# Third long cross attention: three context buffers, keys stacked two pairs of heads at a time, early maxima for two pairs

## The chip, the cores and the metric

The kernel runs on 1 core of one Trainium2 chip. The metric is device time in microseconds (us). Before the change it is 7869.26 us, the median of 3 runs (7866.73 to 7894.56).

## The reference, cut to what matters

A decoder of four layers runs over 32 batch items of 100 tokens with width 128. Each layer has a self attention, a cross attention and a feed-forward block. Three of the four cross attentions are "long": the queries of an item meet all 1444 rows of its context.

```
q = x @ Wq + bq ; k = ctx @ Wk + bk ; v = ctx @ Wv + bv      # split in H heads of 128 / H
a = softmax(q k^T / sqrt(128 / H)) over the 1444 context rows (layer 1: masked)
x = x + (a v) @ Wo + bo
```

Layers 0 and 1 have H = 16 heads of 8 features. The cross attention inside layer 3's decoder block has H = 8 heads of 16 features, and it is the third long one.

## The kernel before

All three long cross attentions are one function, `cross_attention`, called as `s1x` (layer 0), `s4x` (layer 1, masked) and `s10x` (layer 3). It works on one batch item at a time, and the work on one item is cut in NE steps. The queries and keys are each split in three bf16 parts, and six products of parts (`TERMS`) are stacked along the rows of TensorE. That makes 48 rows for a head of 8 features, so two heads fit (X = 2), and 96 rows for a head of 16, so one fits (X = 1). P is the number of head pairs (X = 2) or of single heads (X = 1, where the code still says `pair`): 8 in either case. NE is 24 for `s1x` and `s4x`, and 12 for `s10x`.

In step g of item t TensorE does first the "ring units" of the step, then the scores of the step (`scores`, L758, 8 matmuls into one of two score buffers), then in every second step the products with the values of two steps (`values`, L776). ScalarE takes the exponential of the scores (L896). A ring unit is a matmul into one of three PSUM banks and a reader on another engine:

- `m` (L705): scores of one third of the keys, of which VectorE takes the maximum (L977). They serve the shift of a later item's softmax. With n = 1 they are those of the next item, with n = 2 those of the item after it: these are the early maxima, of the first AHEAD pairs.
- `K` (L712): keys of item t + 3 from the context; ScalarE copies them out with the bias (L829).
- `V` (L717): values of item t + 1 from the context; ScalarE copies them out (L838).
- `s` (L721): the shift of item t + 1, turned; ScalarE copies it to `shiftT` (L843).
- `Z`, `z`, `O`: the output of item t - 1.

`slots` writes out by hand which units stand in which step; `AT` gives the steps of all but `m`. In `s10x`, K stands in steps 6, 7 and 8, V in steps 2, 4 and 5, and s in step 10. Steps 0 to 8 hold 21 maxima of the next item (pairs 1 to 7), steps 9, 10 and 11 one early maximum each (pair 0).

The keys take a long way: after K, ScalarE rounds them (`head`, L814, after step 9's exponential), GpSimd subtracts (L914), ScalarE rounds the rest (`mid`, L818, after step 11's), GpSimd subtracts again (L917). SyncE then writes six terms to DRAM (`put_parts`, L587) and reads them back stacked (`stack_keys`, L596) into one of two buffers `kst`. A `quad` is a fourth of the heads of `s1x` and `s4x`, and half of those of `s10x`; the last quad can be read back only when the item that used the buffer is through with its scores, the others when its first steps are.

SyncE issues all DMAs of the stage in one order. In `body` for item b: the last quad of b + 1, the copy of its queries (L618), `put_parts` for b + 2, its queries (L608), the context of b + 3 (`load_ctx`, L568, behind a wait for V of step b, since there are two buffers `ctx`), the other quads of b + 2, and the shift of b + 1 (`place_shift`, L614). TensorE waits for the context at the first K, for a quad at its first maximum, and for the shift at the scores of step 0. START is the list of units before item 0.

Of the kernel before, what the change touches and what calls it, by code (L numbers as in the profile page):

```python
# [21 lines left out]
B, S, D = 32, 100, 128  # L22
# [4 lines left out]
S2 = 1444  # L27
# [401 lines left out]
def cross_attention(nc, name, G, I, acc, src, H, wq, bq, wk, bk, wv, bv, wo, bo, masked):  # L429
# [19 lines left out]
    NE = H * NCH // 8  # L449
    NQ = H // 4  # L450
    PQ = 4 // X
    NP = 4
    assert X == 2 or not masked
    AHEAD = 3 if X == 2 else 1
    TURN = (P - AHEAD) * NE // P - (0 if X == 2 else 1)
    AT = {"Z": 3, "z": 5, "O": 7, "s": TURN + 5, "V": (2, 4, 6), "K": (12, 13, 14), "head": 16, "mid": 21} if X == 2 else \
         {"Z": 3, "z": 4, "O": 5, "s": TURN + 1, "V": (2, 4, 5), "K": (6, 7, 8), "head": 9, "mid": 11}
# [5 lines left out]
    def slots(t):  # L463

        out = [[] for _ in range(NE)]
        if t <= B - 2:
            own = max_units(1, range(AHEAD, P))
            for g in range(TURN):
                out[g] += own[len(own) * g // TURN:len(own) * (g + 1) // TURN]
            out[AT["s"]].append((("s",), "act"))  # L470
            for n, g in enumerate(AT["V"]):
                out[g].append((("V", n), "act"))
        if t <= B - 3:
            more = max_units(2, range(AHEAD))
            for g in range(TURN, NE):
                n = g - TURN
                out[g] = more[len(more) * n // (NE - TURN):len(more) * (n + 1) // (NE - TURN)] + out[g]
        if t <= B - 4:
            for n, g in enumerate(AT["K"]):
                out[g].append((("K", n), "act"))  # L480
        if t >= 1:
            out[AT["Z"]].append((("Z",), "dve"))
            out[AT["z"]].append((("z",), "act"))
            out[AT["O"]].append((("O",), "dve"))
        return out
# [9 lines left out]
    with Stage(nc, name) as st:  # L495
# [7 lines left out]
        qst = [st.sb(f"qst{j}", [128, P, S], BF16) for j in range(2)]  # L503
        qpart = [st.sb(f"q{n}", [128, TOK], BF16) for n in range(3)]
        qrest = [st.sb(f"qrest{j}", [128, GT]) for j in range(2)]
        ctx = [st.sb(f"ctx{j}", [128, S2]) for j in range(2)]
        k = st.sb("k", [128, S2])
        krest = st.sb("krest", [128, S2])
        kpart = [st.sb(f"k{n}", [128, NCH * KC], BF16) for n in range(3)]
# [29 lines left out]
        ctx_in = [st.sem(f"ctx_in{j}") for j in range(2)]  # L539
        kst_in = [[st.sem(f"kst_in{j}{n}") for n in range(NQ)] for j in range(2)]  # L540
# [17 lines left out]
        def loaded(b, j, n=1):  # L558

            return 8 * n * (b - j) + 16 * n  # L560

        def rows(x, n):
            return slice(64 * x, 64 * x + n)

        @block.sync
        def _(sp):
            def load_ctx(b, j):
                sp.dma_start(ctx[j][:, :], I["ctxT"][b]).then_inc(ctx_in[j], 16)  # L568

            def load_mask(b):  # L570
                after(sp, maskb_done, b)
# [8 lines left out]
            def put_parts(b, j):  # L580

                sp.wait_ge(k_low, b + 1)
                if b >= 2:
                    for quad in range(NQ):
                        sp.wait_ge(kst_in[j][quad], loaded(b - 2, j, X))
# [3 lines left out]
            def stack_keys(b, j, quad):  # L589

                if quad == 0:
                    sp.wait_ge(k_out, 96 * (b + 1))
                terms = G["k_dram"][j].rearrange("t (f h) n -> (t f) (h n)", h=H)
                for x in range(X):
                    at = (x * P + PQ * quad) * NCH * KC
                    sp.dma_start(kst[j][rows(x, RQ), PQ * quad:PQ * (quad + 1), :].rearrange("r p n -> r (p n)"),  # L596
                                 terms[:, at:at + PQ * NCH * KC]).then_inc(kst_in[j][quad], 16)

            def put_queries(half):
                cols = slice(half * TOK // 2, (half + 1) * TOK // 2)  # L600
# [31 lines left out]
            sp.wait_ge(cleared, CLEARS)  # L632
            sp.wait_ge(filled, FILLS)
            put_parts(0, 0)
            for quad in range(NQ):
                stack_keys(0, 0, quad)
            sp.wait_ge(qmax_in[0], loaded(0, 0, X))
            copy_queries(0, 0)
            stack_queries(1, 1)
            sp.wait_ge(ring_full, plan.get(-1, ("V", 2), "full"))  # L640
            load_ctx(2, 0)
            sp.wait_ge(pads_set, PADS)
            put_parts(1, 1)
            for quad in range(NQ - 1):
                stack_keys(1, 1, quad)
            if masked:
                load_mask(1)
                load_maskT(1)
# [4 lines left out]
            def body(b, j):  # L653

                if b <= B - 2:
                    after(sp, sc_full, b * NE)
                    stack_keys(b + 1, 1 - j, NQ - 1)
                    sp.wait_ge(qmax_in[1 - j], loaded(b + 1, 1 - j, X))
                    copy_queries(b + 1, 1 - j)
                if b <= B - 3:  # L660
                    put_parts(b + 2, j)
                    sp.wait_ge(qst_in[j], loaded(b, j, X))
                    sp.wait_ge(shift_step, 6 * (b + 1))
                    stack_queries(b + 2, j)
                    if masked:
                        load_maskT(b + 2)
                if b <= B - 4:
                    sp.wait_ge(ring_full, plan.get(b, ("V", 2), "full"))
                    load_ctx(b + 3, 1 - j)
                if b <= B - 3:  # L670
                    for quad in range(NQ - 1):
# [12 lines left out]
        def _(pe):  # L684
# [5 lines left out]
            def ring_unit(t, j, unit):  # L690

                bank = ring[plan.get(t, unit, "bank")]
                freed_by = plan.get(t, unit, "freed_by")
                if freed_by is not None:
                    pe.wait_ge(READ[freed_by[0]], freed_by[1])
                kind = unit[0]
                if kind == "m":
                    _, n, pair, x, sg = unit
                    b, bj = t + n, j if n == 2 else 1 - j
                    at, w = SEGS[sg]  # L700
                    if sg == 0 and x == 0 and pair == 0:
                        pe.wait_ge(qmax_in[bj], loaded(b, bj, X))
                    if sg == 0 and x == 0 and pair % PQ == 0:
                        pe.wait_ge(kst_in[bj][pair // PQ], loaded(b, bj, X))
                    m = nc.tensor.matmul(bank[0:S, 0:w], qmax[bj][rows(x, RQ), pair, :], kst[bj][rows(x, RQ), pair, at:at + w],  # L705
                                         start=True, stop=True)
                elif kind in ("K", "K0", "K1"):
                    b, bj = (t + 3, 1 - j) if kind == "K" else (int(kind[1]), int(kind[1]))
                    if unit[1] == 0:
                        pe.wait_ge(ctx_in[bj], loaded(b, bj))  # L710
                    at, w = SEGS[unit[1]]
                    m = nc.tensor.matmul(bank[:, 0:w], wk_sb[:, :], ctx[bj][:, at:at + w], start=True, stop=True)  # L712
                elif kind == "V":
                    for c in range(4):
                        cc = unit[1] * 4 + c
                        w = KC if cc < NCH - 1 else LAST
                        m = nc.tensor.matmul(bank[0:w, c * D:(c + 1) * D], ctx[1 - j][:, cc * KC:cc * KC + w], wv_sb[:, :],  # L717
                                             start=True, stop=True)
                elif kind == "s":
                    pe.wait_ge(shift_step, 6 * (t + 2))  # L720
                    m = nc.tensor.transpose(bank[:, 0:S // 2].bitcast(BF16), spart_all[:, :], G["ident_bf"][0:S, 0:S])  # L721
                elif kind == "Z":
                    pe.wait_ge(zraw_done, t)
                    for quad in range(H // 4):
                        m = nc.tensor.transpose(bank[0:S, quad * 128:(quad + 1) * 128], zraw[:, quad * S:(quad + 1) * S], G["ident"][:, :])
                elif kind == "z":
                    pe.wait_ge(z_step, 2 * t)
                    m = nc.tensor.transpose(bank[:, 0:S], z[:, :], G["ident"][0:S, 0:S])
                elif kind == "O":
                    pe.wait_ge(ring_act, plan.get(t, ("z",), "read"))  # L730
                    m = nc.tensor.matmul(bank[:, 0:S], wo_sb[:, :], zT[:, :], start=True, stop=True)
                m.then_inc(ring_full, 1)
# [2104 lines left out]
```

## Time and profile before

| | us |
|---|---|
| median of 3 runs | 7869.26 |
| profiled execution | 7881.51 |
| its span | 7879.7 |
| TensorE matmuls busy | 6686.8 (85%) |
| VectorE busy | 4501.1 (57%) |
| ScalarE busy | 3936.3 (50%) |
| GpSimd busy | 1381.5 (18%) |
| mean granted TensorE clock | 0.899 of full |

A matmul that waits its turn in TensorE's pipeline counts as busy, so 85% is no measure of how close TensorE is to its limit. The profile gives each group of instructions with the idle time of its engine just before it and what ended that idle time. Times in the timeline are from the start of the span.

### The profile page before, as it was taken

The page shows a single profiled execution, that of the slowest core. Times are in us where ns is not written, and L with a number is a line of the kernel's source. Part 1 is how long each engine was busy: PE and PEld are TensorE (multiplying, and loading weights), DVE is VectorE, ACT ScalarE, POOL GpSimd, SP SyncE. Part 2 cuts the span into 40 slices and gives each one's busy share as a digit, 9 for nine tenths or more (in the row PEclk, how much of TensorE's full clock was granted, in tenths as well). Part 3 has the DMA queues.
Part 4 walks back from the last instruction along what each step waited for, and adds up shares of the span by engine and source line. Part 5 has one row for each costly group of instructions (what it writes and reads, how often), then busy time and mean ns, then how long its engine had stood idle before and what let it go on. Part 6 is the DMA issues. An engine that isn't in the chain of part 4 may idle for free. (4 is left out here: it accounts for less than half of the span.)

```text
span 7879.7 us, 190136 instructions
## 1 busy us (share of the span) xinstructions
PE 6686.8 (85%) x74861; PEld 4111.4 (52%) x74861; DVE 4501.1 (57%) x10642; ACT 3936.3 (50%) x9411; POOL 1381.5 (18%) x922
## 2 busy tenths in 40 slices
PE   7979999997989799999988987787669866777787
PEld 4535555664446366666654445454445534555542
DVE  5758888873456577777753335534437634555531
ACT  4745666662146466666643336542227624555531
POOL 1221111110012234334410002200002202112100
PEclk9988999998999899999989997798559977889886
DMA  0015555540000355555510000052110006666600
GB/s 23 1 58 163 159 153 152 165 130 20 0 11 1 90 156 153 146 157 158 155 43 27 0 6 0 0 183 77 45 41 2 1 30 202 177 177 183 181 27 12
DMA packets 287037, 682.90 MB, mean 87 GB/s; under 512 B 113657, under 2 KB 153078, under 8 KB 279374
## 3 DMA queue, kind: packets, MB, share of 16 engines
q1 hardware_dynamic: 286286, 672.33, 29.6%
q8 instruction: 539, 8.83, 0.5%
q14 instruction: 212, 1.74, 0.1%
HBM read 413.78 MB, written 242.88 MB: 83 GB/s over the span
## 5 line engine op out<-in xcount | busy, mean ns | idle before, releaser
L974 DVE CUSTOM_DVE_ANT_0 s4x_junk<-s4x_ps_ring,s4x_maskb 100x482 f32<-100x482 f32 (+1 forms) x1536 | 929.1, 656 | 332.3 <-PE s4x_ps_ring L705 314.8
L977 DVE TENSOR_REDUCE s1x_seg_max<-s1x_ps_ring 100x1 f32<-100x482 f32 (+1 forms) x1536 | 915.0, 651 | 236.9 <-PE s1x_ps_ring L705 212.6
L896 ACT ACTIVATE s4x_p<-s4x_ps_sc 128x800 f32<-128x800 f32 x768 | 637.0, 837 | 230.3 <-PE s4x_ps_sc L758 229.1
L977 DVE TENSOR_REDUCE s10x_seg_max<-s10x_ps_ring 100x1 f32<-100x482 f32 (+1 forms) x768 | 467.1, 653 | 475.1 <-PE s10x_ps_ring L705 465.6
L896 ACT ACTIVATE s1x_p<-s1x_ps_sc 128x800 f32<-128x800 f32 x768 | 629.7, 836 | 142.4 <-PE s1x_ps_sc L758 137.0
L705 PE MATMUL s1x_ps_ring<-s1x_kst,s1x_qmax 48*100 48x482 bf16 (+1 forms) x1536 | 444.8, 408 | 96.3 <-DVE s1x_seg_max L977 74.7
L705 PE MATMUL s4x_ps_ring<-s4x_kst,s4x_qmax 48*100 48x482 bf16 (+1 forms) x1536 | 412.7, 400 | 33.3 <-DMA s4x_kst<-k_parts 15.9
L371 DVE TENSOR_TENSOR s5f_hid<-s5f_acted,s5f_ps_wt 128x400 f32<-128x400 f32 x288 | 163.9, 571 | 329.4 <-ACT s5f_acted L348 217.9
L776 PE MATMUL s1x_ps_zps<-s1x_p,s1x_v 128*32 128x100 f32 x12288 | 348.7, 254 | 1.7 <-issue 1.6
L776 PE MATMUL s4x_ps_zps<-s4x_p,s4x_v 128*32 128x100 f32 x12288 | 344.5, 252 | 2.0 <-issue 2.0
L758 PE MATMUL s1x_ps_sc<-s1x_qst,s1x_kst 51*128 51x100 bf16 x6144 | 336.2, 207 | 1.6 <-ACT s1x_p L896 1.3
L348 ACT ACTIVATE s5f_acted<-s5f_ps_gate,s5f_b 128x400 f32<-128x400 f32 x288 | 171.1, 594 | 313.7 <-PE s5f_ps_gate L309 311.6
L896 ACT ACTIVATE s10x_p<-s10x_ps_sc 128x800 f32<-128x800 f32 x384 | 309.3, 830 | 23.3 <-PE s10x_ps_sc L758 15.0
L758 PE MATMUL s4x_ps_sc<-s4x_qst,s4x_kst 51*128 51x100 bf16 x6144 | 318.6, 204 | 0.0
L758 PEld LDWEIGHTS s4x_ps_sc<-s4x_qst,s4x_kst 51*128 51x128 bf16 x6144 | 264.0, 94 | 101.9 <-issue 0.2
L750 PE MATMUL s4x_ps_sc<-s4x_maskbT,ident_bf 64*128 64x400 bf16 x1536 | 314.9, 336 | 0.0
L750 PE MATMUL s4x_ps_sc<-s4x_maskbS,s4x_swap 64*128 64x400 bf16 x1536 | 307.9, 328 | 0.0
L758 PEld LDWEIGHTS s1x_ps_sc<-s1x_qst,s1x_kst 51*128 51x128 bf16 x6144 | 230.1, 98 | 124.1 <-issue 56.3
L705 PEld LDWEIGHTS s1x_ps_ring<-s1x_kst,s1x_qmax 48*100 48x100 bf16 x1536 | 143.2, 121 | 264.9 <-DVE s1x_seg_max L977 178.0
L776 PEld LDWEIGHTS s1x_ps_zps<-s1x_p,s1x_v 128*32 128x32 f32 x12288 | 261.9, 110 | 34.3 <-issue 2.7
L712 PE MATMUL s10x_ps_ring<-s10x_ctx,s10x_wk 128*128 128x482 f32 (+1 forms) x192 | 142.8, 843 | 161.2 <-DMA s10x_ctx<-in_ctxT 151.3
L705 PE MATMUL s10x_ps_ring<-s10x_kst,s10x_qmax 96*100 96x482 bf16 (+1 forms) x768 | 254.9, 408 | 27.4 <-DMA s10x_kst<-k_parts 25.3
(668 smaller groups left out, 14750.9 us busy)
## 6 DMA issues: line engine op xcount, KB each, us to landing
k_parts<-s1x_k SPq DMA_DIRECT2D x192, 384.0 KB, 4.9
s1x_kst<-k_parts SPq DMA_DIRECT2D x256, 288.0 KB, 4.9
k_parts<-s4x_k SPq DMA_DIRECT2D x192, 384.0 KB, 5.3
s4x_kst<-k_parts SPq DMA_DIRECT2D x256, 288.0 KB, 5.0
k_parts<-s10x_k SPq DMA_DIRECT2D x192, 384.0 KB, 4.1
s10x_kst<-k_parts SPq DMA_DIRECT2D x64, 1152.0 KB, 7.4
s7xa_ctx<-in_ctx SPq DMA_DIRECT2D x32, 768.0 KB, 4.3
s1x_ctx<-in_ctxT SPq DMA_DIRECT2D x32, 722.0 KB, 5.0
```

Of the source, the lines that this page charges most:

```text
L348: i = nc.scalar.activation(acted[u % 2][:, :], gate_ps[u % 2][:, 0:GT], ACT.Gelu_apprx_tanh, bias=b1_sb[:, u:u + 1])
L371: nc.vector.tensor_tensor(hid[j][:, :], src[:, :], wt_ps[e % 2][:, 0:GT], ALU.mult).then_inc(hid_ready, 1)
L705: m = nc.tensor.matmul(bank[0:S, 0:w], qmax[bj][rows(x, RQ), pair, :], kst[bj][rows(x, RQ), pair, at:at + w], start=True, stop=True)
L712: m = nc.tensor.matmul(bank[:, 0:w], wk_sb[:, :], ctx[bj][:, at:at + w], start=True, stop=True)
L750: nc.tensor.matmul(dst, pick[at, :], tile, start=(y == 0), stop=False, skip_group_check=True)
L758: m = nc.tensor.matmul(sc[g % 2][:, y, slot * S:(slot + 1) * S], kst[j][rows(x, RS), pair, c * KC:(c + 1) * KC], qst[j][rows(x, RS), pair, ...
L776: m = nc.tensor.matmul(zps[32 * n:32 * n + 32, quad * S:(quad + 1) * S], v1_all[j][:, at:at + 32], tile, start=(c == 0), stop=(c == NCH - 1))
L896: nc.scalar.activation(p[g % NP][:, :, :], sc[g % 2][:, :, 0:4 * S], ACT.Exp, scale=scale).then_inc(exp_done, 1)
L974: nc.vector.tensor_tensor_reduce(junk[((3 * pair + sg) * X + x) % 2][:, 0:w], bank[0:S, 0:w], maskb[bj][:, at:at + w], 1.0, -3.0e38, ALU.a ...
L977: nc.vector.tensor_reduce(top, bank[0:S, 0:w], AX.X, ALU.max).then_inc(ring_dve, 1)
```

## The change

In all three stages there are three context buffers, and the load of item b + 3 is issued at the start of item b, behind the last part of the keys and ahead of the copy of the queries and of `put_parts`. It waits for V of step b - 1. The context of item 2 is loaded at the start with the first two. The keys are stacked in NPART = 4 parts of two pairs. For `s1x` and `s4x` that is the quad as before; in `s10x` each of two quads becomes two parts, with a semaphore each. In `s10x` AHEAD is 2 and no more 1: TURN falls from 9 to 8, so 18 maxima stand in steps 0 to 7 and none in step 8, `s` moves to step 9, and six early maxima stand in steps 9 to 11, two in each, behind what else the step has.

```diff
-    AHEAD = 3 if X == 2 else 1
+    NPART = P // 2
+    early_parts = range(NPART - PQ // 2)
+    late_parts = range(NPART - PQ // 2, NPART)
+    AHEAD = 3 if X == 2 else 2
...
-            for g in range(TURN, NE):
-                n = g - TURN
-                out[g] = more[len(more) * n // (NE - TURN):len(more) * (n + 1) // (NE - TURN)] + out[g]
+            first = TURN if X == 2 else TURN + 1
+            for g in range(first, NE):
+                n = g - first
+                part = more[len(more) * n // (NE - first):len(more) * (n + 1) // (NE - first)]
+                out[g] = part + out[g] if X == 2 else out[g] + part
...
-        ctx = [st.sb(f"ctx{j}", [128, S2]) for j in range(2)]
+        ctx = [st.sb(f"ctx{j}", [128, S2]) for j in range(3)]
...
-            def load_ctx(b, j):
-                sp.dma_start(ctx[j][:, :], I["ctxT"][b]).then_inc(ctx_in[j], 16)
+            def load_ctx(b):
+                if b >= 3:
+                    sp.wait_ge(ring_full, plan.get(b - 4, ("V", 2), "full"))
+                sp.dma_start(ctx[b % 3][:, :], I["ctxT"][b]).then_inc(ctx_in[b % 3], 16)
...
-                    at = (x * P + PQ * quad) * NCH * KC
-                    sp.dma_start(kst[j][rows(x, RQ), PQ * quad:PQ * (quad + 1), :].rearrange("r p n -> r (p n)"),
-                                 terms[:, at:at + PQ * NCH * KC]).then_inc(kst_in[j][quad], 16)
+                    at = (x * P + 2 * part) * NCH * KC
+                    sp.dma_start(kst[j][rows(x, RQ), 2 * part:2 * part + 2, :].rearrange("r p n -> r (p n)"),
+                                 terms[:, at:at + 2 * NCH * KC]).then_inc(kst_in[j][part], 16)
...
-            load_ctx(0, 0)
-            load_ctx(1, 1)
+            for b in range(3):
+                load_ctx(b)
...
                 if b <= B - 2:
                     after(sp, sc_full, b * NE)
-                    stack_keys(b + 1, 1 - j, NQ - 1)
+                    for part in late_parts:
+                        stack_keys(b + 1, 1 - j, part)
+                    if b <= B - 4:
+                        load_ctx(b + 3)
                     sp.wait_ge(qmax_in[1 - j], loaded(b + 1, 1 - j, X))
                     copy_queries(b + 1, 1 - j)
...
-                if b <= B - 4:
-                    sp.wait_ge(ring_full, plan.get(b, ("V", 2), "full"))
-                    load_ctx(b + 3, 1 - j)
                 if b <= B - 3:
-                    for quad in range(NQ - 1):
-                        sp.wait_ge(sc_full, b * NE + 6 * (quad + 1))
-                        stack_keys(b + 2, j, quad)
+                    for part in early_parts:
+                        sp.wait_ge(sc_full, b * NE + 6 * (2 * part // PQ + 1))
+                        stack_keys(b + 2, j, part)
...
-                    if sg == 0 and x == 0 and pair % PQ == 0:
-                        pe.wait_ge(kst_in[bj][pair // PQ], loaded(b, bj, X))
+                    if sg == 0 and x == 0 and pair % 2 == 0:
+                        pe.wait_ge(kst_in[bj][pair // 2], loaded(b, bj, X))
```

The matmuls of K and V read `ctx[b % 3]` and `ctx[(t + 1) % 3]` in the same way.

## Rows read from the trace of the kernel before

**Rows 1.** Windows: us, busy us and count per engine, granted clock, DMA share, GB/s.

```profile
545.00:1810.00 1265.00, 1139.32 (x21201) 725.50 (x21202) 984.77 (x1852) 834.39 (x1169) 193.30 (x66) 0.96 0.55 153
2680.00:4070.00 1390.00, 1340.49 (x24271) 866.69 (x24271) 1009.46 (x3378) 871.51 (x1169) 524.75 (x162) 0.98 0.55 149
6545.00:7516.00 971.00, 757.93 (x10546) 510.16 (x10545) 498.69 (x1006) 486.71 (x724) 169.67 (x58) 0.89 0.62 181
```

**Rows 2.** Waits, 6545 to 7516 us: total us, times, longest.

```profile
PE s10x_ps_ring L712 <- DMA s10x_ctx<-in_ctxT: 150.1, 29, 6.5
PE s10x_ps_sc L758 <- DMA s10x_qst<-s10x_shiftT: 34.5, 29, 1.4
PE s10x_ps_ring L705 <- DMA s10x_kst<-k_parts: 4.6, 3, 4.2
```

**Rows 3.** Groups by shape, same stretch: busy us, mean ns, idle before.

```profile
L712 PE MATMUL s10x_ps_ring<-s10x_ctx,s10x_wk 128*128 128x482 f32 x116 | 101.3, 973 | 150.1 <-DMA s10x_ctx<-in_ctxT 150.1
```

**Rows 4.** Timeline of SyncE's DMA issues: start, duration, line, count.

```profile
6578.56 0.78 SPq L614 DMA_DIRECT2D s10x_qst<-s10x_shiftT  x1
...
6900.28 0.41 SPq L596 DMA_DIRECT2D s10x_kst<-k_parts  x1
...
6906.86 4.72 SPq L587 DMA_DIRECT2D k_parts<-s10x_k  x6
...
6912.62 1.16 SPq L568 DMA_DIRECT2D s10x_ctx<-in_ctxT  x1
6916.08 0.32 SPq L596 DMA_DIRECT2D s10x_kst<-k_parts  x1
...
7443.64 0.78 SPq L614 DMA_DIRECT2D s10x_qst<-s10x_shiftT  x1
```

**Rows 5.** Timeline of TensorE through one item: start, duration, line, count, idle before.

```profile
6901.47 0.53 PE L758 MATMUL s10x_ps_sc<-s10x_qst,s10x_kst 99*128 99x100 bf16 x8 [1.18 <-DMA s10x_qst<-s10x_shiftT]
...
6918.52 1.95 PE L712 MATMUL s10x_ps_ring<-s10x_ctx,s10x_wk 128*128 128x482 f32 x2 [4.00 <-DMA s10x_ctx<-in_ctxT]
...
6921.73 1.81 PE L712 MATMUL s10x_ps_ring<-s10x_ctx,s10x_wk 128*128 128x482 f32 x2
...
6926.00 1.07 PE L712 MATMUL s10x_ps_ring<-s10x_ctx,s10x_wk 128*128 128x480 f32 x2 [0.34 <-DVE s10x_seg_max L977]
...
6927.27 0.37 PE L705 MATMUL s10x_ps_ring<-s10x_kst,s10x_qmax 96*100 96x482 bf16 x1
...
6932.67 0.53 PE L758 MATMUL s10x_ps_sc<-s10x_qst,s10x_kst 99*128 99x100 bf16 x8 [1.19 <-DMA s10x_qst<-s10x_shiftT]
```

**Rows 6.** Windows of one us in that item, columns as in rows 1.

```profile
6905.00:6906.00 1.00, 1.00 (x16) 0.99 (x15) 0.76 (x2) 0.57 (x3) 1.00 (x1) 1.00 0.99 247
...
6917.00:6918.00 1.00, 0.00 (x0) 0.00 (x0) 0.00 (x0) 0.00 (x0) 0.00 (x0) 0.50 1.11 272
```

**Rows 7.** DMA issues: count, KB each, median us from issue to landing.

```profile
s10x_kst<-k_parts SPq DMA_DIRECT2D x61, 1152.0 KB, 7.4
...
s10x_ctx<-in_ctxT SPq DMA_DIRECT2D x29, 722.0 KB, 6.7
```

**Rows 8.** DMA issues of the first long stage, from the page.

```profile
s1x_kst<-k_parts SPq DMA_DIRECT2D x256, 288.0 KB, 4.9
```

**Rows 9.** Timeline of the last item that stacks keys, all engines.

```profile
7483.69 4.29 SPq L587 DMA_DIRECT2D k_parts<-s10x_k  x6
...
7491.71 0.32 SPq L596 DMA_DIRECT2D s10x_kst<-k_parts  x1
...
7498.68 0.61 PE L705 MATMUL s10x_ps_ring<-s10x_kst,s10x_qmax 96*100 96x482 bf16 x1 [4.20 <-DMA s10x_kst<-k_parts]
```

**Rows 10.** SyncE's own waits, 620 to 1760 us.

```profile
SPq L568 <- PE s1x_ps_ring L717: 90.6, 29, 11.3
```

**Rows 11.** Timeline of TensorE before the first item of the third stage.

```profile
6521.14 6.60 PE L705 MATMUL s10x_ps_ring<-s10x_kst,s10x_qmax 96*100 96x482 bf16 x12 [20.66 <-DMA s10x_kst<-k_parts]
6529.01 5.15 PE L712 MATMUL s10x_ps_ring<-s10x_ctx,s10x_wk 128*128 128x482 f32 x6 [1.27 <-DMA s10x_ctx<-in_ctxT]
```

More of the change, by code:

```diff
@@ L538, in cross_attention @@
         ring_full, ring_dve, ring_act = (st.sem(n) for n in ("ring_full", "ring_dve", "ring_act"))
-        ctx_in = [st.sem(f"ctx_in{j}") for j in range(2)]
-        kst_in = [[st.sem(f"kst_in{j}{n}") for n in range(NQ)] for j in range(2)]
+        ctx_in = [st.sem(f"ctx_in{j}") for j in range(3)]
+        kst_in = [[st.sem(f"kst_in{j}{n}") for n in range(NPART)] for j in range(2)]
         qmax_in, qst_in = ([st.sem(f"{n}{j}") for j in range(2)] for n in ("qmax_in", "qst_in"))
@@ L583, in put_parts, with stack_keys @@
                 if b >= 2:
-                    for quad in range(NQ):
-                        sp.wait_ge(kst_in[j][quad], loaded(b - 2, j, X))
+                    for part in range(NPART):
+                        sp.wait_ge(kst_in[j][part], loaded(b - 2, j, X))
                 for t, (_, pk) in enumerate(TERMS):
                     sp.dma_start(G["k_dram"][j, t], kpart[pk][:, :]).then_inc(k_out, 16)
-            def stack_keys(b, j, quad):
-                if quad == 0:
+            def stack_keys(b, j, part):
+                if part == 0:
                     sp.wait_ge(k_out, 96 * (b + 1))
@@ L634, in _ @@
             put_parts(0, 0)
-            for quad in range(NQ):
-                stack_keys(0, 0, quad)
+            for part in range(NPART):
+                stack_keys(0, 0, part)
             sp.wait_ge(qmax_in[0], loaded(0, 0, X))
@@ L639, in _ @@
             stack_queries(1, 1)
-            sp.wait_ge(ring_full, plan.get(-1, ("V", 2), "full"))
-            load_ctx(2, 0)
             sp.wait_ge(pads_set, PADS)
             put_parts(1, 1)
-            for quad in range(NQ - 1):
-                stack_keys(1, 1, quad)
+            for part in early_parts:
+                stack_keys(1, 1, part)
             if masked:
@@ L666, in body @@
                         load_maskT(b + 2)
-                if b <= B - 4:
-                    sp.wait_ge(ring_full, plan.get(b, ("V", 2), "full"))
-                    load_ctx(b + 3, 1 - j)
                 if b <= B - 3:
-                    for quad in range(NQ - 1):
-                        sp.wait_ge(sc_full, b * NE + 6 * (quad + 1))
-                        stack_keys(b + 2, j, quad)
+                    for part in early_parts:
+                        sp.wait_ge(sc_full, b * NE + 6 * (2 * part // PQ + 1))
+                        stack_keys(b + 2, j, part)
                 if masked and b <= B - 4:
@@ L707, in ring_unit @@
                 elif kind in ("K", "K0", "K1"):
-                    b, bj = (t + 3, 1 - j) if kind == "K" else (int(kind[1]), int(kind[1]))
+                    b = t + 3 if kind == "K" else int(kind[1])
                     if unit[1] == 0:
-                        pe.wait_ge(ctx_in[bj], loaded(b, bj))
+                        pe.wait_ge(ctx_in[b % 3], 16 * (b // 3 + 1))
                     at, w = SEGS[unit[1]]
-                    m = nc.tensor.matmul(bank[:, 0:w], wk_sb[:, :], ctx[bj][:, at:at + w], start=True, stop=True)
+                    m = nc.tensor.matmul(bank[:, 0:w], wk_sb[:, :], ctx[b % 3][:, at:at + w], start=True, stop=True)
                 elif kind == "V":
@@ L716, in ring_unit @@
                         w = KC if cc < NCH - 1 else LAST
-                        m = nc.tensor.matmul(bank[0:w, c * D:(c + 1) * D], ctx[1 - j][:, cc * KC:cc * KC + w], wv_sb[:, :],
+                        m = nc.tensor.matmul(bank[0:w, c * D:(c + 1) * D], ctx[(t + 1) % 3][:, cc * KC:cc * KC + w], wv_sb[:, :],
                                              start=True, stop=True)
```

## The prediction

> **What bounds the kernel now.** The diff touches one function in three stages, so the stages come first, as windows. In `s1x` and `s4x` TensorE is busy 90% and 96% of the time at a clock of 0.96 and 0.98. In the item loop of `s10x` it is busy 78% at 0.89 [rows 1]. The list of waits for that loop says where the rest is: 150.1 us in 29 waits for the context, 5.18 us each, and 34.5 us in 29 waits for the shift, 1.19 us each. The keys from DRAM are waited for only three times, 4.6 us in all [rows 2]. VectorE (498.69 us in 971) and ScalarE (486.71) are half idle there [rows 1], so neither is the bound.
>
> The timeline of SyncE gives the period. The shift is placed once an item; from 6578.56 to 7443.64 lie 27 periods, 32.04 us each [rows 4]. TensorE's timeline shows one of the shorter ones, 31.20 us from the scores of step 0 (6901.47, called t0 below) to the next ones (6932.67) [rows 5]. In it the context is issued at 6912.62, behind the six writes of the keys [rows 4], and TensorE stands still 4.00 us for it and resumes at 6918.52 [rows 5]. While it stands the granted clock drops from 2.4 to 1.2 GHz (0.50 in the slice at 6917) [rows 6], and the first K matmuls behind the wait run at that clock: the pair at 6921.73 lasts 1.81 us, the last one, at 6926.00, 1.07 us [rows 5]. The group's mean of 973 ns a matmul says that this is so in nearly every item [rows 3]. So the wait costs twice, once as idle time and once as slow matmuls.
>
> How much is the second part? A mean clock of 0.89 over 971 us [rows 1], between 0.5 and 1, is 0.22 x 971 = 214 us at 1.2 GHz, or 7.1 us an item over 30. About 1.6 us of that is idle (6917 to 6918.52) [rows 5, 6]. The other 5.5 us do work that full clock does in about 2.8; I take 2.7 us lost an item.
>
> **The change, part by part.**
>
> *Context loaded at the start of the item.* It lands some 7 us after issue (6.7 median [rows 7]), and its first reader comes 17.05 us after t0 (6918.52 - 6901.47), 13 without the wait [rows 5]. The wait goes: 5.18 us of idle time and 2.7 us of slow clock, 7.9 us an item.
>
> *`s` one step earlier, maxima done one step earlier.* The shift is copied out and issued in step 9 or 10. The wait was 1.19 us [rows 2]. Steps 9 to 11 last 5.40 us from the first maximum to the next t0, that wait included [rows 5], so 1.4 us a step: one step earlier is enough, and 1.19 us goes. If the DMA has to queue behind the keys, up to 1.19 stays.
>
> *Units moved.* The number of maxima per item stays 24. Three move from steps 0 to 8 to steps 9 to 11; One lasts 0.37 us on TensorE and overlaps its neighbours [rows 5]; I take 0.2, so 0.6 us leaves the one stretch and enters the other. VectorE's 16.6 us an item (498.69 over 30) [rows 1] are at most 0.69 for each of 24 readings; six fill 4.1 of the 5 us that steps 9 to 11 will last (5.40 - 1.19 + 0.6 + `s`), so they hide.
>
> *TensorE alone* would then need 32.04 - 5.18 - 2.7 - 1.19 = 22.97 us; with 0.2 for a step that VectorE holds up, 23.2 us an item.
>
> *What is late next: the keys' round trip.* This is a loop through two items that the context wait hid. Its legs:
> 1. From the first early maximum of step 9 to `put_parts`: step 9's exponential must be done before `head`, then `head`, GpSimd, `mid`, GpSimd. `put_parts` starts at 6906.86, t0 + 5.4; the step 9 that it follows is one period before 6927.27, at 6896.07: 10.8 us [rows 4, 5]. Ahead of step 9's scores stand now `s` and one more maximum, 0.4 us: 11.2 us.
> 2. From `put_parts` to the read-back: 6906.86 to 6916.08, 9.2 us [rows 4], with the context issued in between; 7483.69 to 7491.71, 8.0 us, where none is [rows 9]. Now the context stands ahead of the writes in the same queue. The late keys keep the engines busy till about 6906.8 (still 247 GB/s at 6905 [rows 6]); 722 KB more at 240 GB/s is 3.1 us. The writes were not ready before t0 + 5.4 and start moving about 1 us later, so they are held up 1.3 to 3.1 us and at best 0. Leg: 8.0 to 11.1; I take 9.3.
> 3. From the read-back's issue to landing: 7.0 us for the 1152 KB of a quad (7491.71 to 7498.68) [rows 9]. Pairs 0 and 1, which is all that steps 9 to 11 read, are now the first half. The bounds are 3.5 (all of it scales) and 7.0 (the halves land together). 288 KB land in 4.9 us in `s1x` [rows 8], though two are issued as a pair. I take 5.0.
>
> Sum: 11.2 + 9.3 + 5.0 = 25.5 us, more than TensorE's 23.2. So the keys set the period: TensorE waits about 2.3 us before step 9's maxima, less than the 4.00 us in which the clock was seen to fall. The bounds: 11.2 + 8.0 + 3.5 = 22.7 (then TensorE binds) and 11.2 + 11.1 + 7.0 = 29.3.
>
> *The other side of the split.* The late quad (pairs 4 to 7) becomes two parts too. Pair 4 is needed at step 3 in place of 4, at about t0 + 4.5; the quad was issued at t0 - 1.2 and moving till t0 + 5.3 [rows 4, 6], and its first half is through by about t0 + 3. Nothing. If the halves landed together, 1 us an item; that stays within the range. SyncE's two more issues of some 0.35 us each are ahead of waits. Behind `put_parts`, SyncE no longer waits for V before it stacks; that frees `k_out`'s wait alone.
>
> The Trainium skill (DMA: Bandwidth & Descriptors, Anatomy of one DMA) gives a transfer about 2.0 us fixed plus its bytes over 436 GB/s, and in its section Bandwidth advises 1 MiB or more per DMA, which speaks against cutting 1152 KB in halves. By that formula the half is an estimated 3.4 us and the whole 4.7; the trace has 7.0 for the whole, so the measurement decides. With 3.4 in leg 3 the sum would be 23.9.
>
> *`s1x` and `s4x`.* There the parts are the quads as before. SyncE's wait of 90.6 us for V [rows 10] ends nothing that TensorE waits for: no context wait is in the TensorE column there. The DMAs are at 0.55 share [rows 1], so a context 10 us earlier fits. Cost 0 +- 3 us a stage; a context ahead of the writes could delay early keys by 3 us, but they are read only in step 15 of 24.
>
> *Ends.* Before item 0 of `s10x` TensorE waits 20.66 us for a whole quad and 1.27 for the context of item 2 [rows 11]; a half lands some 2 us earlier, the 1.27 goes, and three more maxima cost 3 x 0.57. In item 29 the wait of 4.20 us [rows 9] shrinks by 2 to 3. With the two other starts: 6 us gained.
>
> *Sum.* (32.04 - 25.5) x 29 = 190 us, plus 6, is 196 us. The profiled execution took 7881.5 us (span 7879.7), 12.3 above the median of the runs. 7881.5 - 196 = 7685.5, less 12.3: **7673 us**.
>
> **The rivals.**
>
> *B, TensorE binds.* The keys land before step 9 (legs 2 and 3 at their low ends). Period 23.2: 8.84 x 29 = 256, plus 6: 7607 us. For it: the late keys can now be issued up to 1 us earlier, since the shift no longer stands before them late. Against it: item 29, without a context in the queue and without K, landed its quad 15.0 us after `put_parts` (7483.69 to 7498.68), and 4.20 us late [rows 9].
>
> *C, the wait only moves.* The halves land together and the context holds up the writes in full: 29.3 us an item. TensorE then waits some 6 us before step 9 and works at 1.2 GHz behind it. 2.7 x 29 = 79, plus 6: 7784 us. For it: all DMAs share one queue. Against it: rows 8.
>
> *D, slower.* Each half of the keys costs the engines as much as the whole did, since the runs in DRAM and in each row are half as long. With x us a piece the late parts end at t0 - 1 + 2x, the context 3 later, the writes 7 later, part 0 x later, and step 9 to t0 is 5: the period is 14 + 3x. At x = 7 it is 35 us, (35 - 32.04) x 29 = 86 us slower: 7955 us. It decides from x = 6.0; a half is 3.5 by scaling. 4.9 for 288 KB, latency included [rows 8], is against it.
>
> *E, no effect.* The 5.18 us was never the context but something that ends at the same time. The slice at 6917 has every engine at 0.00 and only DMA at work [rows 6], so hardly.
>
> **How the numbers follow.** A measurement of this kernel tells 0.5% (39 us) from no change. Mine, with a period of 24.3 to 27: 0.52, its own range 7630 to 7713. B 0.22, C 0.19, D 0.04, E 0.03. Faster: 0.52 + 0.22 + 0.19 = 0.93; same 0.03; slower 0.04. The range from 7600 to 7790 takes in B and C, and leaves out D, E and tails.
>
> **What would show it.** The wait L712 <- `ctx` gone from the list, and L712's mean near 560 ns; the wait L758 <- `shiftT` gone; a new wait L705 <- `kst` of 1.5 to 3 us in some 29 items at step 9, with the clock mostly at 1.0 through it; `put_parts` to the next `kst` issue near 9.3 us; the distance between two shifts near 25.5 us; `s1x` and `s4x` within 3 us of before. Mine is wrong if that wait is under 0.5 us or above 3.5, if the clock falls behind it, or if `s1x` or `s4x` move by over 5 us.

## The result and the profile after

The changed kernel takes 7682.17 us, the median of 4 runs (7676.11 to 7685.23); the kernel before takes 7871.1 on the same chip. The ratio is 0.9753, with a 95% interval of 0.9733 to 0.9773. The forecast was 7673 in a range of 7600 to 7790. The profiled execution took 7685.2 us, 196.3 less than that of before.

The windows of the changed kernel, with the columns of [rows 1]:

```profile
545.00:1805.00 1260.00, 1136.13 (x21203) 723.86 (x21204) 984.82 (x1849) 834.39 (x1169) 193.27 (x66) 0.96 0.55 153
...
6540.00:7326.00 786.00, 711.62 (x10543) 501.74 (x10543) 496.04 (x1007) 487.52 (x723) 171.35 (x59) 0.96 0.74 223
```

The item loop of `s10x` went from 971 us to 786, with the same work in it; TensorE's busy share went from 78% to 91%, its clock from 0.89 to 0.96, the DMA share from 0.62 to 0.74. From the first scores of item 0 to those of the last item it is 979.1 us before and 793.2 after, 186.0 less. The stretch from the first projection of `s10x` to item 0 is 5.6 shorter, `s1x` 4.7 and `s4x` 2.4.

The list of waits in that window (total us, times, longest) answers [rows 2]:

```profile
PE s10x_ps_ring L710 <- DMA s10x_kst<-k_parts: 53.7, 28, 3.7
...
PEld s10x_ps_ring L710 <- ACT s10x_shiftT L848: 31.4, 17, 2.3
```

Neither the context nor the shift's DMA is in it any more. In their place stands the wait for the keys, 1.92 us in each of 28 items. The last line is a wait of the weight loads of the same matmuls; where both stand, as in item 13 below (1.50 and 1.37 us), TensorE's last release is the DMA. The K matmuls run at full clock in nearly every item (min/median/max ns; 1008 was the median before):

```profile
L717 PE MATMUL s10x_ps_ring<-s10x_ctx,s10x_wk x192: 564/567/1174, 6490.3 to 7282.2; 128*128 128x482 f32 x128, 128*128 128x480 f32 x64
```

One item in the timeline of the changed kernel, all engines; it answers [rows 4, 5]:

```profile
6881.92 4.79 SPq L594 DMA_DIRECT2D k_parts<-s10x_k  x6
...
6890.81 0.92 SPq L603 DMA_DIRECT2D s10x_kst<-k_parts  x2
...
6895.62 0.78 SPq L621 DMA_DIRECT2D s10x_qst<-s10x_shiftT  x1
...
6895.83 0.58 PE L710 MATMUL s10x_ps_ring<-s10x_kst,s10x_qmax 96*100 96x482 bf16 x2 [1.37 <-DMA s10x_kst<-k_parts]
...
6899.47 0.78 SPq L603 DMA_DIRECT2D s10x_kst<-k_parts  x2
...
6900.30 0.43 SPq L575 DMA_DIRECT2D s10x_ctx<-in_ctxT  x1
...
6906.48 4.33 SPq L594 DMA_DIRECT2D k_parts<-s10x_k  x6
```

Read it as a circle: the writes at 6881.92, the read-back 8.9 us later at 6890.81, TensorE released by its first part 5.0 us later at 6895.83, the next writes 10.65 us after that at 6906.48. The late keys (6899.47) and the context (6900.30) stand in the queue ahead of those writes.

The same three legs, worked out from the timeline of each traced kernel as means over items 1 or 2 to 28, in us. "Maximum" is the first one behind the last K:

| kernel | maximum to writes | writes to read-back | read-back to maximum | period | item loop |
|---|---|---|---|---|---|
| before | 10.80 | 9.02 | 12.26 | 32.08 | 979.1 |
| changed | 10.81 | 9.89 | 5.18 | 25.83 | 793.2 |
| e1, head after step 8 | 9.09 | 11.26 | 4.96 | 25.29 | 775.1 |
| e2, early context alone | 10.72 | 10.44 | 7.20 | 28.38 | 869.6 |
| e3, keys in two quads | 10.75 | 9.79 | 7.24 | 27.78 | 856.8 |
| e4, AHEAD 1 | 10.49 | 9.65 | 5.13 | 25.27 | 781.9 |
| e5, no context traffic | 10.75 | 8.85 | 5.12 | 24.72 | 759.1 |
| e6, context late | 11.00 | 8.75 | 11.58 | 31.34 | 949.4 |
| e7, context an item further ahead | 10.83 | 8.96 | 6.27 | 26.04 | 801.9 |
| e8, e7 and head after step 8 | 9.19 | 9.09 | 6.20 | 24.48 | 751.3 |
| r9, r10 and head after step 8 | 9.81 | 9.00 | 5.11 | 23.91 | 737.7 |
| r10, e7 with the context behind the early keys | 10.75 | 8.73 | 5.26 | 24.74 | 762.5 |
| r11, two useless matmuls | 10.69 | 9.39 | 5.20 | 25.27 | 776.9 |
| r12, changed kernel again | 10.74 | 9.83 | 5.06 | 25.72 | 784.0 |

That the legs sum to the period is no evidence: they do so in any periodic kernel, and before, the last one held 4.4 us in the mean in which the keys lay ready. What shows a circle that binds is that the work at its end starts just when the wait for it is over, and that an edit to one leg moves the period by as much. In the changed kernel the first early maximum starts 0.14 us after its keys have landed, in each of items 1 to 28 (both figures are worked out from the landings in the traces). The edits to one leg follow below: e3, e5 and r10.

The period of the same kernel is 25.83 us in one trace and 25.72 in another, and its item loop 793.2 and 784.0. Differences of that size between two rows of the table show nothing by themselves.

### The profile page after: what moved, and what is told of

Its sections match the earlier page's. It is cut to its first block and busy times, and to the rows that moved or that the text cites. A ratio compares the mean times of both kernels' runs of the same rounds, so it can differ in the third digit from the quotient of the medians.

```text
span 7683.2 us, 190293 instructions
## 1 busy us (share of the span) xinstructions
PE 6630.9 (86%) x74861; PEld 4099.7 (53%) x74861; DVE 4497.2 (59%) x10642; ACT 3939.2 (51%) x9411; POOL 1382.4 (18%) x922
## 5 line engine op out<-in xcount | busy, mean ns | idle before, releaser
L781 PEld LDWEIGHTS s4x_ps_zps<-s4x_p,s4x_v 128*32 128x32 f32 x12288 | 258.6, 109 | 32.0 <-issue 0.3
```

What stands on the lines that cost most here:

```text
L781: m = nc.tensor.matmul(zps[32 * n:32 * n + 32, quad * S:(quad + 1) * S], v1_all[j][:, at:at + 32], tile, start=(c == 0), stop=(c == NCH - 1))
```

## The experiments

Each comparison is a ratio to the kernel before on the same chip. e1 to e4 share a chip, e5 to e8 another and r9 to r12 a third, so across these groups ratios are compared, not times.

**e1, the loop cut at ScalarE.**

```diff
-         {..., "K": (6, 7, 8), "head": 9, "mid": 11}
+         {..., "K": (6, 7, 8), "head": 8, "mid": 10}
```

> The changed kernel, with `head` after step 8 and `mid` after step 10 in s10x, in place of 9 and 11. Theory A (the keys' round trip sets the period: step 9's first maximum to put_parts 10.8 us, to the read-back 9.9, to the next such maximum 5.2): head no longer stands behind the wait for the keys, so the wait leaves the loop. Period falls from 25.8 us to 23.2 to 24.2, total to about 7620 us (7605 to 7640); the wait L710 <- kst shrinks to under 1 us an item. Theory B (TensorE's own work is 25.8 us an item): within 8 us of the changed kernel, 7682. Theory C (the DMA engines are full at 223 GB/s): at most 10 us off, wait for the keys stays near 1.9 us an item.

Measured: 7658.3 us, 0.9736 (0.9720 to 0.9753). The edit did its part: the first leg fell by 1.7 us and the wait for the keys halved (changed kernel 53.7):

```profile
PEld s10x_ps_sc L763 <- ACT s10x_p L901: 30.6, 54, 1.2
PE s10x_ps_ring L710 <- DMA s10x_kst<-k_parts: 29.1, 25, 3.1
```

But the second leg grew by 1.4, and the period fell by 0.5 us, not by 2. Theories B and C as I had put them, and A's number, all missed. `put_parts` now comes 3.8 us after the item's start in place of 5.2, and the read-back is issued at the same 15.1 (3.81 + 11.26; 5.19 + 9.89 before the edit). Earlier writes only stand longer behind the late keys and the context.

It is not this queue that fixes the period in most items, though. From the start of step 1's scores to that of the next item lie 24.86 to 24.89 us in 22 of 28 items, while the wait for the keys before step 9 is anything from 0.17 to 1.40 us in them. What all 22 have is a wait of step 1's scores for ScalarE, 0.3 to 0.9 us, which no kernel with `mid` after step 11 has at step 1. In one item:

```profile
6754.49 1.41 ACT L819 ACTIVATE s10x_k<-s10x_k 128x1444 bf16<-128x1444 f32 x1
...
6756.05 2.93 POOL L919 TENSOR_TENSOR s10x_krest<-s10x_k 128x1444 f32<-128x1444 f32 x1 [17.48 <-ACT s10x_k L819]
...
6759.01 1.41 ACT L823 ACTIVATE s10x_k<-s10x_krest 128x1444 bf16<-128x1444 f32 x1 [1.09 <-POOL s10x_krest L919]
...
6760.32 2.28 ACT L901 ACTIVATE s10x_p<-s10x_ps_sc 128x800 f32<-128x800 f32 x3
...
6761.20 0.53 PE L763 MATMUL s10x_ps_sc<-s10x_qst,s10x_kst 99*128 99x100 bf16 x8 [0.89 <-ACT s10x_p L901]
...
6786.07 0.53 PE L763 MATMUL s10x_ps_sc<-s10x_qst,s10x_kst 99*128 99x100 bf16 x8 [0.89 <-ACT s10x_p L901]
```

ScalarE stands still 1.09 us before `mid` (L823) for GpSimd (POOL), the exponential of step 11 stands behind `mid`, and step 1 needs its score buffer. So the edit took the keys' circle off and put another in its place: step 1 to step 8, `head`, GpSimd, `mid`, the exponential of step 11, step 1. The remaining items are longer, and in five of them the clock fell behind the wait for the keys. What the queue alone would have allowed is not shown by this run.

**e2, the early context alone.** In `s10x` two quads and AHEAD 1, as before the change:

```diff
-    NPART = P // 2
-    AHEAD = 3 if X == 2 else 2
+    PW = PQ
+    NPART = P // PW
+    AHEAD = 3 if X == 2 else 1
...
-                                 terms[:, at:at + 2 * NCH * KC]).then_inc(kst_in[j][part], 16)
+                                 terms[:, at:at + PW * NCH * KC]).then_inc(kst_in[j][part], 16)
...
```

> The kernel before with the three context buffers and the early load alone: in s10x the keys are stacked in two quads and AHEAD is 1, as before. Theory A: the context wait is replaced by a wait for the whole quad before step 9. Legs 10.8 + 9.9 + 7.2 = 27.9 us an item, with the clock down behind the longer wait 28 to 29: total 7750 us (7735 to 7790), that is 60% of the gain. Theory D (the context wait was all there was to gain): the same as the changed kernel, 7682 +- 10.

Measured: 7759.39 us, 0.9864 (0.9848 to 0.9881), period 28.38. The early context alone brings 0.0136 of the 0.0247, 55%, and D falls. A whole quad still takes 7.3 us to land:

```profile
s10x_kst<-k_parts SPq DMA_DIRECT2D x54, 1152.0 KB, 7.3
```

**e3, the changed kernel with two quads.** The edits of e2 without that of AHEAD, which stays 2.

> The changed kernel with the keys of s10x stacked in two quads of 1152 KB again (AHEAD stays 2). Theory A: only the last leg, read-back to first early maximum, grows, from 5.2 to about 7.2 us; period 27.5 to 28.5, total 7740 us (7725 to 7765). Theory E (two DMAs of 576 KB land as late as one of 1152, the split gives nothing): 7682 +- 10.

Measured: 7754.27 us, 0.9856 (0.9839 to 0.9872). Of the three legs only the last moved, from 5.18 to 7.24 us. The split in halves is worth 2.06 us of leg and 1.95 of period. TensorE stands still at another place here, at pair 4, which is the first maximum of the late quad: 2.47 us in the mean, and only 0.34 before step 9. One such wait:

```profile
6873.31 0.79 PE L711 MATMUL s10x_ps_ring<-s10x_kst,s10x_qmax 96*100 96x482 bf16 x3 [2.21 <-DMA s10x_kst<-k_parts]
```

The first early maximum still starts 0.14 us after its keys have landed, in each of 28 items, so the circle is the same one.

The Trainium skill (DMA: Bandwidth & Descriptors, Anatomy of one DMA) has a fit for DMAs issued from GpSimd, 2.0 us and the bytes over 436 GB/s. It would give an estimated 3.4 us for a half and 4.7 for a whole. Issued from SyncE here, both measured larger, 5.2 and 7.2 to the first reader.

**e4, the changed kernel with AHEAD 1.**

```diff
-    AHEAD = 3 if X == 2 else 2
+    AHEAD = 3 if X == 2 else 1
...
-            first = TURN if X == 2 else TURN + 1
+            first = TURN
...
-                out[g] = part + out[g] if X == 2 else out[g] + part
+                out[g] = part + out[g]
```

> The changed kernel with AHEAD 1 in s10x: 21 maxima in steps 0 to 8, one early one in each of steps 9 to 11, s in step 10. Theory A: the first leg stays 10.7 to 10.8 us, so the period stays near 25.8; the wait for the shift comes back (some 1.2 us an item) but off the loop, save that the late keys are issued later and so the writes land later. Total 7682 to 7710 us. Theory F (moving s and the maxima gives the 1.19 us an item of the shift wait in full): 7717 us or more.

Measured: 7661.75 us, 0.9739 (0.9723 to 0.9756). The shift's wait is back, and the kernel is no slower for it: its time lies under A's range of 7682 to 7710 and its ratio under the changed kernel's 0.9753, though the intervals overlap.

```profile
PEld s10x_ps_sc L763 <- DMA s10x_qst<-s10x_shiftT: 36.1, 28, 1.7
PE s10x_ps_ring L710 <- DMA s10x_kst<-k_parts: 25.8, 25, 4.4
PE s10x_ps_sc L763 <- DMA s10x_qst<-s10x_shiftT: 23.8, 27, 1.2
```

The two waits trade: 53.7 us for keys became 25.8 for keys and 23.8 for the shift. A TensorE that waits less at one place of the item waits more at the other, for it waits out a circle that runs elsewhere. F falls: early maxima for two pairs and the earlier `s` bring nothing here. They may even cost a little: with the wait in two places the clock fell in 2 of 28 items, in the changed kernel in 13 (see r11), and the period is 25.27. Against e4, e2 differs in the split alone: its last leg is 2.07 us longer, the clock falls in all 28 items, and the period is 3.1 us longer.

**e5, the context's traffic taken away.** `s10x` loads three contexts and leaves out 29; their K and V are not computed from the right rows.

```diff
-                    if b <= B - 4:
+                    if b <= B - 4 and X == 2:
                         load_ctx(b + 3)
...
-                        pe.wait_ge(ctx_in[b % 3], 16 * (b // 3 + 1))
+                        pe.wait_ge(ctx_in[b % 3], 16 * (b // 3 + 1) if X == 2 else 16)
```

> The changed kernel, in which s10x loads the context of items 0 to 2 alone and leaves the other 29 loads out (K and V of later items read one of these three; that part of the result is not computed). It measures what the context's place ahead of the writes costs. Theory A: only the leg from put_parts to the read-back shrinks, from 9.9 us to 8.0 to 8.6 (it was 8.0 where no context was in the queue); period 25.8 to 24.1-24.5, total 7640 us (7625 to 7655). Theory G (the writes take 9.9 us of themselves, or the bytes in sum bind): under 0.4 us an item, 7670 or more, or else the full 3.1 us of the transfer, 7605 or less.

Measured: 7642.6 us, 0.9710 (0.9692 to 0.9729). The total is A's, and G falls. The second leg fell from 9.89 to 8.85 us, less than A's 8.0 to 8.6, and the others stayed within 0.1; the period fell by 1.11. So the context ahead of the writes costs 1.0 us an item, a third of the 3.1 I had worked out for its bytes. That a load ahead of the writes holds them up agrees with the Trainium skill (DMA: Bandwidth & Descriptors, Queues, rings and completion order), by which each DMA engine takes the descriptors of a queue in ring order. The rest of the 3.1 us presumably passes while the writes are not ready; that was not traced.

**e6, the context back behind the queries.**

```diff
-                    if b <= B - 4:
-                        load_ctx(b + 3)
                     sp.wait_ge(qmax_in[1 - j], loaded(b + 1, 1 - j, X))
...
+                if b <= B - 4:
+                    load_ctx(b + 3)
                 if b <= B - 3:
                     for part in early_parts:
```

> The changed kernel with the context of item b + 3 issued again behind put_parts and the queries, still with three buffers, parts of two pairs and AHEAD 2. Theory A: what counts is the place in the order of issue; the context lands some 17 us after the start of the item and is waited for in step 6, 4 to 6 us an item with the clock down behind it, as before: total 7840 to 7880 us, no gain. Theory H (the third buffer, the split and the early maxima bring half or more of the gain without the early issue): 7780 us or less.

Measured: 7835.62 us, 0.9957 (0.9941 to 0.9974), 4 us under A's range; H falls. A third buffer, halves and early maxima without the early issue bring 33 us in all, and the context wait is back:

```profile
PE s10x_ps_ring L717 <- DMA s10x_ctx<-in_ctxT: 138.3, 24, 8.2
...
PE s10x_ps_ring L710 <- DMA s10x_kst<-k_parts: 0.7, 2, 0.5
```

Here the wait for the shift is gone too, 34.5 us before [rows 2]. That is about as much as the gain, but the traces do not let it be put down to that wait in full: the wait for the context grew from 5.21 to 5.73 us an item, and the period fell by 0.74 us and not by 1.19. So with the context as the bound the shift's wait was worth 0.7 us an item at most (the third buffer and the split changed with it), and with the keys as the bound nothing (e4).

**e7, the context an item further ahead.** In the place of e6, but that of item b + 4, when V of step b has freed its buffer (the context of item 3 is issued at the start):

```diff
+                if b <= B - 5:
+                    load_ctx(b + 4)
                 if b <= B - 3:
                     for part in early_parts:
```

> The changed kernel with the context issued behind put_parts and the queries again, but that of item b + 4 in place of b + 3 (with three buffers it may go in as soon as V of step b is done), so it is a whole item ahead of its reader and no longer between the late keys and the writes. Theory A: the leg put_parts to read-back falls from 9.9 to 8.5 to 9.0 us, the leg to the early maximum grows by 0 to 0.5 us because the context is still moving; period 24.8 to 25.4, total 7655 us (7645 to 7672). Theory C (bytes in sum bind): within 8 us of the changed kernel.

Measured: 7700.74 us, 0.9789 (0.9773 to 0.9806), outside A's range and above the changed kernel's 0.9753, with intervals that touch. It is no faster, at least. C's number missed too. The second leg fell by 0.93 as A has it; the third grew by 1.09 where I had 0 to 0.5. The context is issued 3.2 us ahead of the read-back and delays it:

```profile
6915.53 1.13 SPq L575 DMA_DIRECT2D s10x_ctx<-in_ctxT  x1
6918.72 0.79 SPq L603 DMA_DIRECT2D s10x_kst<-k_parts  x2
```

**e8, e7 with `head` after step 8.** `"head": 8, "mid": 11` on top of e7.

> As e7, with head after step 8 too (mid stays after step 11). With head early (e1) the period stood at 24.87 us in many items, with the read-back always 15.0 us after the item's start though put_parts came at 4.26: there the queue (late keys, context, writes) was the loop. Theory A': with the context out of that queue both loops shorten; put_parts at about t0 + 4.5, read-back at t0 + 12.8 to 13.5, the wait for keys near 0, and TensorE's own work binds at 23.2 to 23.8 us: total 7612 us (7600 to 7632). Theory B (TensorE's own work with its short waits is 24.9 us an item): not under 7645.

Measured: 7660.84 us, 0.9741 (0.9721 to 0.9760). A' missed for the same leg, 6.20 us. The total agrees with B, but the traced period of 24.48 us is under the 24.9 that B gives TensorE alone. The period is also under the 24.87 at which e1 stood. I expected that from the queue, but `mid` stands after step 11 again, and step 1's wait for ScalarE is gone with it, so this run does not tell the two apart. The first early maximum starts 0.14 us after its keys have landed in each of 28 items: the keys' circle binds, with a first leg of 9.19.

**r10 and r9, the context behind the early keys.** In `s10x` alone (r9 has `head` after step 8 besides):

```diff
-                    if b <= B - 4:
+                    if X == 2 and b <= B - 4:
                         load_ctx(b + 3)
...
                 if b <= B - 3:
                     for part in early_parts:
                         sp.wait_ge(sc_full, b * NE + 6 * (2 * part // PQ + 1))
                         stack_keys(b + 2, j, part)
+                if X == 1 and b <= B - 5:
+                    load_ctx(b + 4)
```

> As r9, with head back after step 9. It tells apart what failed in e7 (leg read-back to maximum 6.3 us). Theory A: legs 10.8 + 8.9 + 5.1 = 24.8 us an item, total 7655 us (7640 to 7668). Theory I (that leg grew in e7 for another reason than the context ahead of the keys): leg near 6.3 again, 26 us, 7690 us or more.

> The changed kernel with, in s10x alone, head after step 8 and the context of item b + 4 issued behind the early keys, not behind the queries (s1x and s4x stay as changed). In e8 the leg read-back to early maximum was 6.2 us in place of 5.1 since the context moved ahead of the first part of the keys; here it should be 5.0 to 5.3, the leg put_parts to read-back stays at 8.8 to 9.2. Theory A': TensorE's own work binds at 23.2 to 23.9 us an item, total 7625 us (7605 to 7645), the fastest so far. Against it: the shift's DMA now queues behind the context, and step 0 waits 0.5 to 1.5 us for it; then 7650 to 7670.

Measured: r10 7642.29 us, 0.9722 (0.9706 to 0.9738); r9 7624.48 us, 0.9697 (0.9681 to 0.9714). In r10 the third leg is back at 5.26 and the second stays at 8.73, 24.74 us in all against 24.8 expected. I falls: e7 failed on the context ahead of the keys. r9 is the fastest kernel of the study, 237.7 us under before and 46.3 under the changed kernel on the same chip; its runs (7618.78 to 7626.29) do not touch those of r12 (7661.41 to 7683.54). In r9 the keys are hardly waited for, and TensorE waits for ScalarE's copy of the shift instead:

```profile
PEld s10x_ps_ring L714 <- ACT s10x_shiftT L852: 19.6, 29, 0.8
PE s10x_ps_ring L714 <- ACT s10x_shiftT L852: 13.2, 26, 0.6
PE s10x_ps_ring L714 <- DMA s10x_kst<-k_parts: 6.0, 11, 1.2
```

TensorE then is busy 95% of the window at full clock, and the bytes do not bind up to 243 GB/s and a share of 0.81:

```profile
6560.00:7240.00 680.00, 647.80 (x9895) 452.91 (x9895) 459.97 (x938) 461.62 (x683) 164.71 (x57) 1.00 0.81 243
```

That settles B and C for the changed kernel: the same work and the same bytes, in another order, go through in 23.91 us an item.

**r11, useless work in the wait, and r12, the changed kernel beside it.**

```diff
+                    if X == 1 and n == 2 and t >= 0 and pair == 0 and sg == 0:
+                        for _ in range(2):
+                            nc.tensor.matmul(bank[:, 0:w], wk_sb[:, :], ctx[(t + 1) % 3][:, at:at + w], start=True, stop=True)
                     if sg == 0 and x == 0 and pair % 2 == 0:
                         pe.wait_ge(kst_in[bj][pair // 2], loaded(b, bj, X))
```

> The changed kernel with two more matmuls of 0.54 us each (the keys' projection of a resident context, into the PSUM bank that the first early maximum overwrites) ahead of step 9's wait for the keys in s10x: work that serves nothing. Theory J (the wait of 1.9 us costs a second time, since TensorE's granted clock falls in it and the slower steps 9 to 11 let the late keys be issued 1.4 us later): the clock stays up in more items, the items with 6.2 us from the early maximum to the next start get fewer, period 25.8 falls to 25.2-25.7; total 7665 to 7680 against the same chip's changed kernel. Theory B (TensorE's work binds): 29 x 1.07 = 31 us slower. Plain round trip without J: no change, within 5 us.

> The changed kernel itself, on the same chip as r9 to r11: 7682 us by its own record, ratio to before 0.9753; every theory expects 0.973 to 0.977.

Measured: r11 7657.1 us, 0.9737 (0.9721 to 0.9753); r12 7670.81 us, 0.9761 (0.9743 to 0.9779). With 31 us more matmuls the kernel is 13.7 us faster in the medians; the runs do not overlap (7646.94 to 7659.63 and 7661.41 to 7683.54), but the intervals of the ratios do, by a little. The clock is the difference, 0.97 in r12 and 1.00 in r11:

```profile
6560.00:7240.00 680.00, 618.22 (x9229) 436.22 (x9227) 429.14 (x877) 429.24 (x639) 152.59 (x53) 0.97 0.75 229
```

```profile
6560.00:7240.00 680.00, 650.87 (x9458) 446.30 (x9456) 434.12 (x888) 431.75 (x647) 157.05 (x54) 1.00 0.76 230
```

Theory J has the mechanism, and the traces show each step of it. The stretch from the first early maximum to the next item's start, the tail of the item, takes the changed kernel 4.82 us in 15 items of 28 and 6.2 or more in 13 (in r12, the same kernel, it is 12). In these slow tails the clock has fallen. Here is one, TensorE's row, and a one-us window 1.4 us behind it:

```profile
6585.62 0.58 PE L710 MATMUL s10x_ps_ring<-s10x_kst,s10x_qmax 96*100 96x482 bf16 x2 [2.15 <-DMA s10x_kst<-k_parts]
```

```profile
6587.00:6588.00 1.00, 1.00 (x29) 0.71 (x21) 0.26 (x1) 1.00 (x2) 0.00 (x0) 0.50 0.00 0
```

The length of the wait alone does not decide it. The clock fell behind a shorter one and stayed up behind a longer one in the same trace (two rows, and a window behind each):

```profile
7050.15 0.58 PE L710 MATMUL s10x_ps_ring<-s10x_kst,s10x_qmax 96*100 96x482 bf16 x2 [1.83 <-DMA s10x_kst<-k_parts]
7259.55 0.58 PE L710 MATMUL s10x_ps_ring<-s10x_kst,s10x_qmax 96*100 96x482 bf16 x2 [2.20 <-DMA s10x_kst<-k_parts]
```

```profile
7052.00:7053.00 1.00, 1.00 (x21) 0.67 (x14) 0.00 (x0) 1.00 (x2) 0.00 (x0) 0.50 0.00 0
7261.00:7262.00 1.00, 1.00 (x25) 0.67 (x16) 0.50 (x2) 1.00 (x2) 0.00 (x0) 1.00 0.00 0
```

The slow steps delay `put_parts` by 0.3 us (10.94 us behind the first early maximum in place of 10.68); it waits for ScalarE and GpSimd. Above all they delay the last scores, and with them the late keys and the context, so that the writes stand behind these for longer: the second leg of the next item is 10.47 us behind a slow tail and 9.36 behind a fast one. In r11 no item of 29 has a slow tail, and the leg is 9.39.

## Why the prediction was right, point by point

The total was forecast to 9 us, and the fall of the profiled execution to 0.3 (196). The mechanism was right, but such closeness is luck. The item loop gained 186.0 us where the sum had some 192 (190, and 2 to 3 of item 29), the two other stages gained 7.1 where it had nothing, and within the round trip one leg was 0.4 too large and another 0.6 too small. The prediction's own range is also some us off its own sum: periods of 24.3 and 27 give 7639 and 7717, not 7630 and 7713; the measured time lies in either. The steps:

- *The context wait costs idle time and clock, and both go.* Right. No wait for it is left; K's median is 567 ns.
- *The keys' round trip takes over, at 25.5 us.* Right, 25.83. The legs were 11.2, 9.3 and 5.0; they measured 10.81, 9.89 and 5.18. The first was sized too large by the two units that now stand ahead of step 9's scores: they do not delay `head` by 0.4 us. The second was too small by 0.6. Its base of 8.0 was the best case (item 29): without any context traffic it is 8.85 (e5). The context adds 1.04, where I had 1.3. Behind a tail at full clock the leg is 9.36, as forecast; the rest is the clock, two points on.
- *TensorE waits 2.3 us before step 9.* 1.92 measured.
- *That wait is too short for the clock to fall.* Wrong, and one of the signs that I had named against myself. I took the 4.00 us of [rows 5] as if it were what it takes; the clock fell behind waits of 1.83 us and more. It fell in 13 of 28 items, and (10.47 - 9.36) x 13 / 28 gives 0.5 us an item, which r11 took away (25.72 to 25.27).
- *The shift's 1.19 us goes.* It went, but it had no value with the keys as the bound (e4); with the context as the bound it would have been worth 0.7 us an item at most (e6). In the sum it had no part, for I took the larger of the two circles.
- *The split gives 2.0 us.* Right: 7.0 to 5.0 expected, 7.24 to 5.18 measured (e3).
- *`s1x` and `s4x` at 0 +- 3.* `s1x` gained 4.7 us. Its period fell from 37.31 to 37.15, and did so in e6 too, where the context is late but nothing waits for V of the same step, and less in e7, which has that wait (37.26). So SyncE's wait for V [rows 10], which I priced at nothing, probably held up something; what, I did not trace.
- *Ends, 6 us.* The wait for the first quad fell from 20.66 to 17.97, and that of item 29 from 4.20 to 3.48; item loop 186, starts 5.6, the two other stages 7.1, less some 2 spread over the other stages, make 196.5 of span.
- *Rival B (TensorE binds at 23.2).* It did not bind, but its size was right: the two shortest items of r10, where the keys are hardly waited for, take 23.18 us, and r9 as a whole came to 23.91.
- *Rival C (halves land together).* The first half is at its reader after 5.18 us, a whole quad after 7.24 (e3). *Rival D* needs 6.0 us a piece. The second half of the late keys lands 2.8 us behind the first, and that of the early keys 1.8 (means of the changed kernel's trace), so it was far off. *Rival E* fell with the result: the wait for the context went and the time with it, and the early context alone brings 55% of the gain (e2).

## What to carry to other kernels

When a load that binds is moved to the front of a queue, add up what stands behind it there: the next bound was the round trip through memory that the old wait had hidden. Trace such a circle leg by leg; the place where an engine stands still need not lie on it (e3, e4), and an edit that opens one circle can close another (e1). Move a load that has slack behind the transfers that have none (r10), not merely earlier. And a gain on one wait is worth its time only if it lies in the circle that binds: the same 1.19 us an item was worth at most 0.7 in one kernel and nothing in the next.

## What the runs showed of the hardware

TensorE's granted clock fell from 2.4 to 1.2 GHz behind a wait of 1.83 us in one item of the changed kernel and stayed up behind one of 2.20 us in another. Filling the wait with 1.07 us of matmuls that serve nothing kept it up in all 29 items, and the kernel was 13.7 us faster in the medians. The price of the low clock was paid less by TensorE, which had time to spare, than in the DMA queue, by transfers that its last scores release.
